# The affine of the first layernorm moved from GpSimd to VectorE

**Profiler page.** One profiled execution on the slowest core, in us unless ns is written; L12 is line 12 of the kernel. 1 busy time (PEld: TensorE's weight loads), 2 busy tenths in 40 slices (PEclk: granted clock), 3 DMA queues, 4 the chain that ended last, 5 costly groups with the idle time before them and its releaser, 6 DMA issues.

```text
span 1628.6 us, 26953 instructions
## 1 busy us (share of the span) xinstructions
PE 1415.2 (87%) x7064; PEld 940.5 (58%) x7064; DVE 1363.0 (84%) x3642; ACT 1204.7 (74%) x1713; POOL 1379.6 (85%) x2365
## 2 busy tenths in 40 slices
PE   3589999999999999999999999999999999996593
PEld 2466665666665656656666656666566666563262
DVE  4688889899899998899998898988898988875551
ACT  2578888888888888888888888888888888874120
POOL 6799999999999999999999999999999999944203
PEclk9799999999999999999999999999999999998696
DMA  2051111111101111111111111111111111104580
GB/s 78 14 207 53 40 45 47 52 52 41 49 39 52 52 52 39 46 44 52 52 46 46 39 52 52 52 39 51 40 52 52 48 43 39 40 27 171 205 348 26
DMA packets 24283, 104.62 MB, mean 64 GB/s; under 512 B 3088, under 2 KB 3088, under 8 KB 19984
## 3 DMA queue, kind: packets, MB, share of 16 engines
q1 hardware_dynamic: 23184, 101.72, 16.7%
q0 software_dynamic: 1024, 2.10, 0.5%
HBM read 69.21 MB, written 34.60 MB: 64 GB/s over the span
## 4 chain that ended last, share of the span: by engine, by line
POOL 53%; DVE 20%; issue 12%; PE 10%; DMA 1%; POOLq 1%; ACT 1%; DVEq 0%; SPq 0%; ACTq 0%
POOL rstd L346 12%; POOL residual_tok L382 9%; POOL work L368 8%; POOL t_tok L371 8%; DVE work L699 7%; POOL diffs L334 5%; DVE stats L612 5%; DVE t_tok L689 4%; DVE unit_index L693 2%; POOL var L344 2%; POOL sums L333 2%; POOL diffs L336 2%; PE kv L895 2%; POOL diffs L342 1%; PE key L880 1%
## 5 line engine op out<-in xcount | busy, mean ns | idle before, releaser
L895 PE MATMUL kv<-hidden,constants 128*128 128x512 f32 x1024 | 499.9, 601 | 1.2 <-ACT hidden L466 1.2
L346 POOL TENSOR_TENSOR rstd<-var,minus_half 128x8 f32<-128x8 f32 x256 | 424.3, 1657 | 20.1
L461 ACT ACTIVATE hidden<-key,bias_key_recep 128x1024 f32<-128x1024 f32 x256 | 282.9, 1105 | 68.7 <-PE key L880 68.5
L870 PE MATMUL misc<-ident,work 128*128 128x128 f32 x1536 | 205.8, 278 | 128.2 <-DVE work L618 126.4
L870 PEld LDWEIGHTS misc<-ident,work 128*128 128x128 f32 x1536 | 173.9, 142 | 227.0 <-DVE work L618 143.9
L466 ACT ACTIVATE hidden<-hidden 128x1024 f32<-128x1024 f32 x256 | 271.2, 1059 | 8.1
L895 PEld LDWEIGHTS kv<-hidden,constants 128*128 128x128 f32 x1024 | 176.6, 190 | 160.7 <-issue 114.4
L880 PE MATMUL key<-y_chan_hi,w_key_recep_hi 128*128 128x512 f32 x512 | 220.4, 430 | 0.0
L470 ACT ACTIVATE z_tok<-t_tok,shift,rstd 128x128 f32<-128x128 f32 x512 | 208.8, 479 | 15.4 <-POOL shift L349 15.4
L612 DVE BATCH_NORM_STATS2 stats<-t_tok 128x6 f32<-128x128 f32 x1024 | 209.4, 277 | 2.2 <-POOL t_tok L371 2.2
L371 POOL TENSOR_TENSOR t_tok<-work,g_b_twice 128x1024 f32<-128x1024 f32 x64 | 207.0, 3234 | 5.0
(11 more groups left out here) (170 smaller groups left out, 2384.5 us busy)
## 6 DMA issues: line engine op xcount, KB each, us to landing
x_tok<-x_dram SPq DMA_DIRECT2D x64, 512.0 KB, 3.3
out_dram<-x_tok SPq DMA_DIRECT2D x64, 512.0 KB, 2.7
expert_weights<-wff_dram SPq DMA_DIRECT2D x16, 1024.0 KB, 9.4
work<-wff_dram SPq DMA_DIRECT2D x8, 1024.0 KB, 12.3
hidden<-wff_dram SPq DMA_DIRECT2D x4, 1024.0 KB, 9.4
x_tok<-wff_dram SPq DMA_DIRECT2D x4, 1024.0 KB, 10.2
constants<-cst_dram SPq DMA_DIRECT2D x1, 1026.5 KB, 5.8
x_tok<-out_dram,rows POOLq DMA_INDIRECT x16, 2.6
```

The lines of the kernel that those rows point to most:

```text
L346: tt(out=rs, in0=var, in1=exponent, op=ALU.pow).then_inc(s, 1)
L461: nc.scalar.activation(hid[:, ch, :], kps[ch % 2][:, :], ACT.Relu, bias=bias_kr[:, ch:ch + 1]).then_inc(relu_done, 1)
L870: last = turn(ms[:, g * P:(g + 1) * P], src(g), ident[:, :])
L895: last = mm(kv[:, h * HALF:(h + 1) * HALF], col("w_value")[:, ch * P:(ch + 1) * P], hid[:, ch, h * HALF:(h + 1) * HALF], start=(ch == 0), ...
```

**Starting point.**

| what | before |
|---|---|
| time, median of 3 runs | 1627.38 us |
| span of the profiled execution | 1628.6 us |
| busy over the span: PE, DVE, ACT, POOL | 1415.2, 1363.0, 1204.7, 1379.6 us |
| busy from 700 to 1300 us: PE, DVE, ACT, POOL | 554.45, 538.93, 494.43, 561.64 us |
| granted TensorE clock from 700 to 1300 us | 1.00 |
| chain that ended last, largest shares | POOL 53%, DVE 20%, issue 12%, PE 10% |
| eight `bn_stats` of 128 columns (line 612), start to end, near 1004 us | 1.64 us |
| fused pass of 1024 columns with two tensor operands (line 627), mean | 1.21 us |
| idle of DVE in the unit from 1001.28 to 1023.61 us | 0.75 + 0.33 + 0.62 + 0.30 us |

**Reference program.**

```python
def _ln(x, g, b):
    mu = jnp.mean(x, axis=-1, keepdims=True)
    var = jnp.mean(jnp.square(x - mu), axis=-1, keepdims=True)
    return (x - mu) * jax.lax.rsqrt(var + EPS) * g + b

t = x.reshape(b, c, h * w).transpose(0, 2, 1)      # tokens x 128 channels
t = _ln(t, ln0_g, ln0_b)                           # the layernorm of the change
y1 = _ln(t, ln1_g, ln1_b)
t = t + (sigmoid(y1) * y1) @ W_out.T
y2 = _ln(t, ln2_g, ln2_b)
wht = y2 @ W_whiten.T
t = t + sigmoid(wht @ W_recep.T) * (square(relu(wht @ W_key.T)) @ W_value.T)
```

**Modification.** POOL's two passes over `z0` are removed. At the end of its step DVE now runs, for each of the 8 groups, a `scalar_tensor_tensor` that forms `(x + neg_mean) * g0` into `z0`; it waits for these on a semaphore, and then runs 8 more that form `z0 * rstd + b0` into `t0`. The semaphore `t0_ready` counts units and replaces `t0_steps`.

```diff
@@ POOL, step @@
-                if real(a):
-                    wait(pool, z_ready[0], a)
-                    wait(pool, t1_ready, at(a, -2), 2)
-                    nc.gpsimd.tensor_tensor(out=z0, in0=z0, in1=gb0[:, 0:1, :].to_broadcast([P, GROUPS, P]),
-                                            op=ALU.mult).then_inc(t0_steps, 1)
-                    wait(pool, t0_steps, a, 2, 1)
-                    nc.gpsimd.tensor_tensor(out=t0[:, a[0] % 2, :, :], in0=z0,
-                                            in1=gb0[:, 1:2, :].to_broadcast([P, GROUPS, P]),
-                                            op=ALU.add).then_inc(t0_steps, 1)
                 if real(b):
                     ln(3, b)
@@ DVE, step @@
                 if real(a):
-                    wait(dve, t0_steps, a, 2)
+                    wait(dve, t0_ready, a)
                     stats(1, t0[:, a[0] % 2, :, :])
...
                     wait(dve, ln_steps[0], d, LN_STEPS[0])
-                    wait(dve, t0_steps, a, 2)
                     for g in range(GROUPS):
-                        last = ts(z0[:, g, :], xt[:, d[0] % 4, g, :], neg_mean[0][:, g:g + 1],
-                                  rstd[0][:, g:g + 1], ALU.add, ALU.mult)
+                        last = stt(out=z0[:, g, :], in0=xt[:, d[0] % 4, g, :], scalar=neg_mean[0][:, g:g + 1],
+                                   in1=gb0[:, 0, :], op0=ALU.add, op1=ALU.mult)
                     last.then_inc(z_ready[0], 1)
+                    wait(dve, z_ready[0], d)
+                    for g in range(GROUPS):
+                        last = stt(out=t0[:, d[0] % 2, g, :], in0=z0[:, g, :], scalar=rstd[0][:, g:g + 1],
+                                   in1=gb0[:, 1, :], op0=ALU.mult, op1=ALU.add)
+                    last.then_inc(t0_ready, 1)
```

More of the change, by code:

```diff
@@ L189, in metaformer_kernel @@
         z_ready = [sem(f"z_ready{n}") for n in range(4)]
-        t0_steps = sem("t0_steps")
+        t0_ready = sem("t0_ready")
         z1_turned, y1_ready, tanh_ready, silu_ready = sem("z1_turned"), sem("y1_ready"), sem("tanh_ready"), sem("silu_ready")
```

**Estimate beforehand.** POOL was taken as the bound before, DVE and PE after: floors near 20.5 us a unit plus 0.5 us for mutual waiting gave 21.1 us, 1.2 less; over 64 units 77 us, so about 1550 us, within 1505 to 1600.

**Effect.** Run time stayed within half a per cent, up by 0.45%.

| what | before | after |
|---|---|---|
| time, median | 1629.84 us (with the runs beside the change) | 1636.43 us |
| after / before, 95% interval | | 1.0045 [1.0033, 1.0057] |
| span of the profiled execution | 1628.6 us | 1634.2 us |
| POOL busy over the span | 1379.6 us | 1060.6 us |
| DVE busy over the span | 1363.0 us | 1387.6 us |

A forecast was written before the change was run, and what follows sets the result against it.

The forecast's parts named there:

- The step that failed: PE's wait for the slow z2, 1.7 us a unit, would go, leaving PE needing about 20.6 us a unit.
- DVE's and PE's totals: Work per unit after the change: DVE about 20.4 us, PE about 20.6 us, taken as floors near 20.5 us.
- 0.5 us added for waiting on one another: Allowance per unit on top of the DVE and PE floors, since each waits for the other, giving 21.1 us.
- the stall: POOL's g0 pass and DVE's z2 scaling exclude each other from SBUF; without POOL's passes z2 falls 2.1 us, to about 1.2.
- the cost of the pass: DVE's eight added affine instructions at 0.27 us each: sixteen take about 4.3 us, 2.2 us more a unit.
- The way that was named for a slower end: Fused DVE passes cost 0.42 us or more, or shut out POOL: DVE about 22.7 us a unit, 1650 us; slower 0.13.
- POOL as the bound: POOL, busy 561.64 of 600 us, sets the 22.35 us unit; without its two passes, about 15.3 us of work.

**Why the prediction was wrong.**

**The main cause.** The changed kernel runs at the pace of a loop in which DVE and PE take turns, and the change put as much onto that loop as it took off. z2 is DVE's scaling for layernorm 2, which PE transposes next. Ahead of these transposes, before the change, stood eight affine instructions and a z2 stalled by POOL, 2.13 + 3.34 = 5.47 us; after it stand sixteen instructions and an unstalled z2, 2.18 + 2.19 + 1.22 = 5.59 us. So PE's wait stayed, and a usual unit took 22.35 us after and 22.38 before. With neither POOL's passes nor the second DVE pass the kernel took 1507.2 us, with both 1747.9 us.

**Where the 6.6 us come from.** Not from the 0.12 us that the stretch grew by, though 64 times that is close: the usual unit did not get longer. (A likely reason, not tried: before, POOL's residual addition also held that loop up, by up to 0.8 us in each unit.) They come from five pairs of late units, 14.0 us in all in the profiled execution, less a shorter start and small savings. In both kernels one DVE addition starts about 1 us late there. Before, z2 was then stalled less and the delay vanished; after, PE waited 3.04 us and the granted clock was then 0.50 for 3.26 us.

**The step that failed** was that PE would lose its wait of 1.7 us a unit for z2, so that it would need 20.6 us. The forecast used z2's 2.1 us twice: to pay for DVE's second pass, and again to end PE's wait. But the second pass runs ahead of z2 in DVE's fixed order, so z2 came no earlier: PE waited 49.6 us in 26 units after the change, 46.4 us in 27 before. DVE's and PE's totals (20.4 and 20.6 us) were taken as the floor of a unit, with 0.5 us added for waiting on one another; the true term was about 1.7 us (22.3 less 20.6), since the engines alternate on one chain of 22.3 us.

**Right: the stall.** POOL's pass kept z2 back. Without POOL's passes z2 fell from 3.34 to 1.22 us, as forecast, and putting them back into the changed kernel brought a z2 of 2.40 us that ended 1.08 us after POOL's pass. The Trainium skill, GPSIMD Engine Reference, section Key points, says that POOL shares its SBUF interfaces with VectorE, with contention for VectorE instructions that have two SBUF inputs; the trace agrees, since z2 has two, and a fused instruction with two SBUF inputs beside POOL's residual pass took 3.07 us instead of 1.22.

**Right: the cost of the pass.** Eight fused 128-column instructions took 2.18 and 2.19 us; 2.13 to 2.2 was expected. The way that was named for a slower end, fused passes of 0.42 us or a stall of POOL by them, did not happen.

**Half right: POOL as the bound.** POOL was busy for 561.64 of 600 us before and for 422.90 after, in a slower kernel. It was nearly full before, the chain of waits ran through it, and DVE's addition after W_out waited for it in each of 27 units (21.3 us in all); but that chain did not show that a loop of DVE and PE, with the longer affine on it, would be as long without POOL's passes. The Trainium skill, Perfetto Trace Analysis, section Identifying the Most-Contended Engine, advises to optimise the engine of highest occupancy first. Here that engine was POOL, and taking a quarter of its work away gained nothing by itself.

**Order, not amount.** Moving the second DVE pass behind z2, and POOL's residual addition ahead of its layernorm instructions, with no work removed, took 1532.7 us, about what the forecast had promised for the change (1550 us). One move alone did not do it: the residual addition first gave 1628.3 us, because the loop over PE stayed; the second pass behind z2 gave 1671.3 us, because a loop over POOL's layernorm 1 and the residual addition, about as long, then held DVE's addition after W_out back by 2.2 us a unit. That loop was not in the forecast either.

**Still open.** What makes the one DVE addition late in the five units, in both kernels, the profile does not name. With the residual addition alone first the kernel is about 8 us faster than after the change; of the 8.9 us between the two profiled executions 6.1 arise in the first four units and 1.6 in the late ones, and why the start is faster was not worked out. The second pass alone behind z2 gave a usual unit 0.6 us longer than after the change. In its trace POOL's layernorm 1, which lies on the loop over POOL, takes 5.5 us instead of about 4.6: its power instruction (line 346), which starts beside a DVE multiplication of two SBUF inputs, takes 2.67 us instead of 1.67. That would account for it, but was not tried singly.

**What to carry to other kernels.**

When a wait is to disappear, follow the chain back from its end and ask what of the change stands ahead of it in the same engine's order: a saving that is spent ahead of the waiter frees nobody, and may not be booked once for each engine. Sums of busy time are floors that a software pipeline reaches only if no loop through several engines is longer; add up such loops, from an event in one unit to the same event in the next, and look for a second loop of nearly the same length before opening the first. Work that moved to a busy engine can be cheap or dear by its place in the order alone: here 1533, 1628, 1636, 1671 or 1787 us with the same instructions on DVE and POOL.

**What the runs showed of the hardware.**

A fused instruction with two SBUF inputs and a POOL pass shut each other out just as z2's `tensor_tensor` and POOL's g0 pass do. With POOL's passes put back, DVE's silu multiplication started 0.40 us after POOL's residual pass and took 3.07 us, 1.22 alone, and POOL's next small instruction took 1.20 us instead of 0.22. DVE instructions with one input in PSUM pass beside POOL freely: after the change the fused multiplication with `kv` took its usual 1.22 us within POOL's 2.38 us residual pass, which kept its length too. At 128 columns a second tensor costs little: eight one-operand `tensor_scalar` took 2.13 us, eight fused ones 2.18. TensorE's granted clock was 0.50 (1.2 GHz) for 3.26 us after PE had waited 3.04 us for z2, and eight transposes took 1.96 us in that time, where they took 1.09 at 1.00.
